# High-half products first, low-half products last, in every step of a split-precision adjacency product

## The edit

The products of a unit are split in two groups. First come all products with `a_hi` (two thirds of the matmuls), after a wait for the high half; then, after the wait for the low half, the products with `a_lo`. The flag that closes a sum moves to the last low product. The same is done in the half steps at the end of the last pass.

```diff
--- before.py
+++ after.py
@@ -518,19 +518,34 @@
             }
             at = 0
 
-            def product(unit, s, halves=range(HALVES)):
+            def blocks_in(unit):
+
+                return range(SJ) if unit.s is None else [unit.s]
+
+            def high_products(unit, halves=range(HALVES)):
 
                 st = unit.step
                 y_pass = st.p - 1 if unit.use == "own" else st.p
                 sums = acc[:, st.k % 2, :] if unit.use == "own" else spare[:, :]
-                j = st.j0 + s
-                begins = unit.first and s == (unit.s or 0)
-                ends = unit.last and s == SJ - 1
-                for t, (y, a) in enumerate([(y_hi, a_hi), (y_hi, a_lo), (y_lo, a_hi)]):
+                for s in blocks_in(unit):
+                    begins = unit.first and s == (unit.s or 0)
+                    for y in (y_hi, y_lo):
+                        for h in halves:
+                            mm = pe.matmul(sums[:, h * BANK:(h + 1) * BANK], blk(y[:, y_pass % 2, :], st.j0 + s),
+                                           slot(a_hi, st)[:, s, h * BANK:(h + 1) * BANK],
+                                           start=(begins and y is y_hi), stop=False)
+                return mm
+
+            def low_products(unit, halves=range(HALVES)):
+
+                st = unit.step
+                y_pass = st.p - 1 if unit.use == "own" else st.p
+                sums = acc[:, st.k % 2, :] if unit.use == "own" else spare[:, :]
+                for s in blocks_in(unit):
                     for h in halves:
-                        mm = pe.matmul(sums[:, h * BANK:(h + 1) * BANK], blk(y[:, y_pass % 2, :], j),
-                                       slot(a, st)[:, s, h * BANK:(h + 1) * BANK],
-                                       start=(begins and t == 0), stop=(ends and t == 2))
+                        mm = pe.matmul(sums[:, h * BANK:(h + 1) * BANK], blk(y_hi[:, y_pass % 2, :], st.j0 + s),
+                                       slot(a_lo, st)[:, s, h * BANK:(h + 1) * BANK],
+                                       start=False, stop=(unit.last and s == SJ - 1))
                 return mm
 
             def logit(u):
@@ -563,11 +578,9 @@
                     logit(n - FIRST_USE[GATED_FROM] + AHEAD)
                 st = unit.step
                 if st.p == GATED:
-                    u = gated_index(st, unit.s)
-
-                    pe.wait_ge(s_glo, u + 1)
+                    pe.wait_ge(s_ghi, gated_index(st, unit.s) + 1)
                 elif FIRST_USE[st.n] == n:
-                    pe.wait_ge(s_alo, PLAIN_BEFORE[st.n] + 1)
+                    pe.wait_ge(s_ahi, PLAIN_BEFORE[st.n] + 1)
                 if unit.first and unit.use == "own" and (st.p, st.k) not in ((1, 0), (1, 1)):
 
                     pe.wait_ge(s_zt, NC * (st.p - 1) + st.k - 1)
@@ -579,9 +592,12 @@
                 if st.j0 % CB == 0 and not unit.s:
 
                     pe.wait_ge(s_y, y_ready(st.p - 1 if unit.use == "own" else st.p, st.j0 // CB))
-                for s in range(SJ) if unit.s is None else [unit.s]:
-                    mm = product(unit, s)
-                mm.then_inc(s_unit, 1)
+                high_products(unit)
+                if st.p == GATED:
+                    pe.wait_ge(s_glo, gated_index(st, unit.s) + 1)
+                elif FIRST_USE[st.n] == n:
+                    pe.wait_ge(s_alo, PLAIN_BEFORE[st.n] + 1)
+                low_products(unit).then_inc(s_unit, 1)
             epilogue(stages, at, THE_END)
 
 
@@ -589,10 +605,11 @@
 
                 unit = UNITS[t - GROUP]
                 if h == 0:
+                    pe.wait_ge(s_ahi, PLAIN_BEFORE[unit.step.n] + 1)
+                high_products(unit, [h])
+                if h == 0:
                     pe.wait_ge(s_alo, PLAIN_BEFORE[unit.step.n] + 1)
-                for s in range(SJ):
-                    mm = product(unit, s, [h])
-                return mm
+                return low_products(unit, [h])
 
             def project_half(h):
                 pe.wait_ge(s_zt, NC * PASSES - 1 + h + 1)
```

## The program it belongs to

```python
x = layernorm(x + adj @ (f2 * (adj @ (relu(adj @ (f1 * (adj @ (x @ W1)))) @ W2))))   # layer 0
x = layernorm(x + concat([x, adj @ x]) @ weight)                                      # layer 1
m = x @ W_msg + b_msg                                                                 # layer 2
g = sigmoid((m @ W_q) @ (m @ W_k).T / sqrt(128) + gate_bias) * adj * adj
u = relu(concat([x, g @ m]) @ W_upd + b_upd)
x = layernorm(x + layernorm(u) * gamma + beta)
x1 = silu((adj @ x) @ W + b)                                                          # layer 3
x = layernorm(x + silu((adj @ x1) @ W + b))
```

## The kernel as it stood

| quantity | value |
|---|---|
| median of 3 runs | 1713.41 us (1713.12 to 1714.25) |
| span of the profiled execution | 1712.5 us |
| TensorE busy | 1622.0 us (95%), 7618 matmuls |
| VectorE busy | 1280.4 us (75%) |
| ScalarE busy | 1103.1 us (64%) |

### Its profile

The page is one execution under the profiler, slowest core; times in us unless marked ns, Lnnn a source line. Parts: engine busy times, 40 slices in busy tenths (PEclk is TensorE's granted clock), DMA queues, the critical chain, the costliest instruction groups (busy, mean ns, idle before and its releaser), DMA issues. The chain is left out here.

```text
span 1712.5 us, 18888 instructions
## 1 busy us (share of the span) xinstructions
PE 1622.0 (95%) x7618; PEld 761.2 (44%) x7618; DVE 1280.4 (75%) x1423; ACT 1103.1 (64%) x757; POOL 11.3 (1%) x25
## 2 busy tenths in 40 slices
PE   7999999999999999999999999899998899999996
PEld 4444444444444444444444444343444344444442
DVE  6876546653766498649996898989899996455997
ACT  5766847674786586656666677676767666445663
POOL 2000000000000000000000000000000000000000
PEclk9999999999999999999999999999999999999998
DMA  9979789977999789978677364454545797665892
GB/s 365 412 299 398 297 360 391 369 292 323 368 400 412 268 303 414 385 273 316 249 289 276 123 216 164 161 197 162 185 170 211 285 377 287 239 243 194 343 334 113
DMA packets 68423, 490.76 MB, mean 287 GB/s; under 512 B 7824, under 2 KB 7984, under 8 KB 9328
## 3 DMA queue, kind: packets, MB, share of 16 engines
q1 hardware_dynamic: 67104, 485.00, 74.1%
q0 software_dynamic: 1088, 4.49, 0.7%
q10 hardware_dynamic: 144, 0.07, 0.0%
HBM read 420.32 MB, written 69.21 MB: 286 GB/s over the span
## 5 line engine op out<-in xcount | busy, mean ns | idle before, releaser
L903 DVE SCALAR_TENSOR_TENSOR a_lo<-a_ring,a_hi 128x2048 f16<-128x2048 f32 x332 | 752.1, 2288 | 306.6 <-ACT a_hi L709 306.5
L709 ACT ACTIVATE a_hi<-a_ring 128x2048 f16<-128x2048 f32 x332 | 629.4, 1906 | 337.0 <-PE spare L531 195.2
L531 PE MATMUL acc<-a_hi,y_hi 128*128 128x512 f16 x1584 | 478.0, 383 | 58.2 <-DVE a_lo L903 35.4
L531 PE MATMUL acc<-a_hi,y_lo 128*128 128x512 f16 x1584 | 477.9, 383 | 0.0
L531 PE MATMUL acc<-a_lo,y_hi 128*128 128x512 f16 x1584 | 477.2, 382 | 0.0
L531 PEld LDWEIGHTS acc<-a_hi,y_hi 128*128 128x128 f16 x1584 | 152.9, 98 | 254.0 <-DVE a_lo L903 43.4
L531 PEld LDWEIGHTS acc<-a_lo,y_hi 128*128 128x128 f16 x1584 | 155.6, 98 | 191.1 <-issue 6.6
L531 PEld LDWEIGHTS acc<-a_hi,y_lo 128*128 128x128 f16 x1584 | 155.6, 98 | 190.3 <-issue 5.3
L924 DVE SCALAR_TENSOR_TENSOR gates<-gates,a_ring 128x1024 f32<-128x1024 f32 x128 | 155.9, 1218 | 29.4 <-ACT gates L738 29.0
L721 ACT ACTIVATE a_hi<-gates 128x1024 f16<-128x1024 f32 x128 | 134.8, 1053 | 64.4 <-DVE gates L924 64.2
L911 DVE TENSOR_TENSOR a_lo<-gates,a_hi 128x1024 f16<-128x1024 f32 x128 | 155.8, 1217 | 0.0
(11 more groups left out here) (98 smaller groups left out, 671.9 us busy)
## 6 DMA issues: line engine op xcount, KB each, us to landing
a_ring<-adj_dram SPq DMA_DIRECT2D x332, 1024.0 KB, 7.4
saved_squares<-squares SPq DMA_DIRECT2D x64, 1024.0 KB, 12.3
a_ring<-saved_squares SPq DMA_DIRECT2D x64, 1024.0 KB, 4.8
x_T<-xt_dram SPq DMA_DIRECT2D x4, 512.0 KB, 8.1
x_rows<-x_dram POOLq DMA_DIRECT2D x1, 2048.0 KB, 12.1
out_dram<-x_rows POOLq DMA_DIRECT2D x3, 512.0 KB, 4.0
out_dram<-x_rows SPq DMA_DIRECT2D x2, 256.0 KB, 2.0
w<-W_dram POOLq DMA_DIRECT2D x2, 64.0 KB, 5.4
```

The lines of the kernel that those rows point to most:

```text
L531: mm = pe.matmul(sums[:, h * BANK:(h + 1) * BANK], blk(y[:, y_pass % 2, :], j), slot(a, st)[:, s, h * BANK:(h + 1) * BANK], start=(begins ...
L709: act.activation(slot(a_hi, st), loaded(st), ACT.Copy, scale=2.0 ** A_EXP).then_inc(s_ahi, 1)
L903: dve.scalar_tensor_tensor(out=slot(a_lo, st).rearrange("p s c -> p (s c)"), in0=loaded(st).rearrange("p s c -> p (s c)"), scalar=2.0 ** A ...
```

## Timing with the edit

Run time stayed within half a per cent, down by 0.39%.

The kernel after took 1707.08 us (median of 5 runs, 1704.0 to 1710.15) against 1713.68 us before (1713.12 to 1714.66): the ratio is 0.9961, 95% interval 0.9949 to 0.9974, so 6.6 us faster. The forecast was 18 us faster.

The account below looks back on a forecast made before the run. TensorE, busy for 1622.0 of 1712.5 us, was taken to set the pace almost everywhere. Shorter waits on the low half (16 us) and a steadier clock (2 us) made 18 us off: 1695.5 us, range 1685 to 1706.

Parts of the forecast that it names:

- That TensorE sets the pace almost everywhere: Whole kernel: TensorE, busy for 1622.0 of 1712.5 us, was taken as the limit except where it catches up with VectorE's low half.
- The work behind the low half goes at each crossing: At each VectorE-to-TensorE crossing, the wait shortens by eight of twelve matmuls (1.7 us, plain) or four of six (0.86 us, gated).
- Half of the ceiling is kept, in both kinds of step: Waits on the low half: of at most about 24 us plain and 10 us gated, 16 us was counted as gain.
- The loop through logits and sigmoids returns some in the gated pass: Gated pass: earlier sums mean earlier logits, easing VectorE's 29.0 us wait for the sigmoids; no separate size given.
- Two microseconds from the clock: Matmuls behind long stalls: shorter stalls may avoid the half-speed pairs, some 1.2 us at one stall, 2 us in all.
- The way to slower that was priced: Extra wait inside each step: a 0.05 us gap in 460 steps and units would cost 23 us; slower given 0.04.

## Looking back

### Why the prediction was wrong

The direction held: the change was forecast to make the kernel faster, and it did, by 6.6 us (1713.7 to 1707.1 us, ratio 0.9961). The size did not: 18 us were forecast, to 1695.5 us, with a range of 1685 to 1706 us that misses the time by 1 us.

**Main cause: VectorE's in-order chain, not TensorE's stall, sets the time where TensorE stalls.** TensorE catches up with the low half only while VectorE works off an epilogue. There VectorE runs with hardly a gap, and what TensorE needs next (`z_T`, `xn`, a gate, a sigmoid that depends on one) stands further back in that same queue. TensorE's waits on the low half fell from 58.1 to 28.2 us, all its waits only from 80.1 to 71.4 us. Three runs show it. With the new order in the gated pass alone the time was 1714.96 us, the kernel before's 1714.99. With two of three Newton rounds (the steps that refine the reciprocal root) left out of every layer norm, six VectorE operations 0.2 us apart each time (25 us in 21 norms), the kernel after took 1686.4 us, 20.7 less. And the kernel before with the same cut took 1686.7 us, as fast as the new order, though it waited 24.4 us more on the low half; all its waits were only 5.5 us more, and a higher mean clock (0.994 against 0.991, some 5 us by estimate) made up for them. With the cut, two projections of the last pass followed each other after 28.88 us in both orders; in the kernel after it was 30.07 us, 1.19 us more, which is what VectorE does more in one norm. Under the new order a microsecond of VectorE was worth 20.7 / 25 = 0.8 us; a microsecond less of standing at the low half was worth 6.6 / 29.9 = 0.2. Both ratios take in what the clock did.

**That TensorE sets the pace almost everywhere.** TensorE's busy share of 95% was read as the limit. The share is an average: in a burst of the gated pass VectorE was busy for 34.62 of 35.00 us and TensorE for 29.7. The Trainium skill says in "Trainium Kernel Development and Optimization", section "Performance Expectations", that matmul busy time is a bad measure of the distance to the roofline (the most that the hardware allows), because matmuls are pipelined; this trace agrees: TensorE's busy time rose from 1622.0 to 1623.2 us while the span fell by 7.5 us.

**The work behind the low half goes at each crossing, 1.7 us in a plain step and 0.86 in a gated unit.** Right as a description of the stall. In a burst of the last pass it fell from 2.58 to 0.86 us, in a gated burst from 2.91 to 2.05 us. The 0.216 us a matmul that this rested on is half of the 0.43 us at which the trace's pairs follow each other. The Trainium skill gives in "TensorE: Matmul & The Clock Gate", section "Wait — 56ns, not 53.3ns?", 215.7 ns from start to start for 512 columns at the full clock; the trace agrees.

**Half of the ceiling is kept, in both kinds of step.** This is the step that failed. The ceiling was 24 us in plain steps and 10 us in gated units; half of it was counted, 16 us (half of 34 would be 17). The saturated VectorE was named as the reason for the half, and the half was then taken over plain and gated alike. In the gated pass nothing was kept (ratio 1.0 alone), where about 5 us had been counted. In plain steps alone the gain was 8.3 us (1706.7 against 1715.0 us), about 12 had been counted. In plain steps some stalls shrank or went without a new wait behind them: at 708 and 777 us one of 2.5 us fell to 0.8, and three of 1.1 us at 818, 856 and 893 us went altogether, 1.3 us of lead each at first and 1.0 us kept. Others were answered by a wait for VectorE's next result. At 640 us the new order led by 4.8 us; at 660 us it was 0.9 us behind, after a wait of 3.60 us for `z_T` in place of 0.47 and 1.5 us lost to the lower clock behind it. In each of two bursts of the last pass 3.3 us of lead went the same way.

**The loop through logits and sigmoids returns some in the gated pass.** Earlier sums were to mean earlier logits and less waiting of VectorE. They didn't: VectorE's wait for the sigmoids went from 29.0 to 28.1 us, and inside the gated burst VectorE was idle for 0.4 us of 35, so an earlier logit could not speed it there.

**Two microseconds from the clock.** Behind the 3.64 us stall the matmuls ran at half speed (1.2 GHz); with the stall cut to 2.38 us they did not, as forecast. But a new stretch at the lower clock appeared at the start: TensorE began 2.3 us earlier, then stood 2.51 us in place of 1.22 in front of the third projection, which took 3.65 in place of 2.02 us. With the old order put back in the first two units it took 2.02 us and ended 0.9 us sooner. So the first crossing, counted as a gain, was a loss of about a microsecond. In the last pass half-clock stretches behind the stalls did vanish, but the time won there went into the waits for `z_T` and `xn`. Over repeated runs the mean clock was 0.984 to 0.985 in the old order and 0.989 in the new; the one run of the new order at 0.986 took 1709.2 us, where eight of the old at 0.986 took 1712.9 to 1714.4. So some 2 us of the 6.6 may go with the clock, about what was forecast; one run does not settle it.

**The way to slower that was priced, a gap of 0.05 us before the low products at each step.** Nothing of it is seen: where the low half is ready the four low products start 0.43 us behind the pair before them, and from 1400 to 1600 us the new order stays 4.5 us ahead to a tenth.

**Could the projection simply wait longer?** The obvious repair, TensorE's projection and transposes one unit later in the last pass, made it slower: 1712.3 us against 1707.1. The wait for `z_T` went, a stall of 3.46 us on the low half took its place, TensorE ran at half the clock behind it (sixteen matmuls in 6.3 us in place of 3.5), and the late projection left VectorE idle for 2.11 us. How much of the loss is the place and how much the clock is not shown.

Open: how much the old order in the first two units is worth. Its run took 1704.6 us (ratio 0.9939, 0.9926 to 0.9952), and the interval overlaps that of the kernel after (0.9949 to 0.9974). Open too is how the gain would split between waiting and clock, as no run held the clock fixed.

### What to carry to other kernels

Before pricing a shorter wait, look at what the waiting engine needs next and from whom: if the same engine that it waits for supplies that too, and has no gap in its timeline in between, the wait only moves. Measure the supplier's busy share in the stretch of the stall, not over the span; here 20 us lay in 25 us of tiny layer-norm operations, and 6.6 us in reordering the engine that was 95% busy. A stage that seems to come too early for its own engine may be what keeps the limiting engine fed, so moving it is tried, not assumed. And the granted clock is compared along with the times: here it differed by 0.003 to 0.005 between the two orders, which is 5 us or more of TensorE's time by estimate.

### What the runs showed that was not expected

- 29.9 us less waiting on the low half came with 6.6 us less time with three Newton rounds, and 24.4 us less with none with one round (1686.4 and 1686.7 us), where the clock was lower in the new order (0.991 against 0.994).
- An earlier start can cost time: TensorE began 2.3 us sooner, its next stall was 2.51 in place of 1.22 us, and the projection behind it ran at the lower clock, 3.65 us in place of 2.02.
- Two stalls of nearly the same length can be followed by different clocks: in the kernel before, matmul pairs came 0.85 us apart behind a stall of 2.58 us at 1621 us, and 0.43 us apart behind one of 2.49 us at 708 us.
- Runs of one kernel differ along with the clock: of five runs of the kernel after the two slowest, 1709.2 and 1710.2 us, had a mean granted clock of 0.986 and 0.985, the other three, 1704.0 to 1707.1 us, had 0.989. The kernel before spread over 1712.9 to 1718.1 us in thirty later runs, so the first five runs of each, 1704.0 to 1710.15 against 1713.12 to 1714.66 us, don't show that the new order is less steady.
